# Reordered loads, later operands and GpSimd sums in a fast-matrix-multiply kernel on eight cores

### Which function is being tuned?

```python
def reference(x, itok_B_4_50, itok_B_1_7, L0_cond_A, L0_cond_B, L1_cond_weight, L1_cond_bias, ...):
    # layer 0: x is (8, 512, 2048), rank 16
    B_req = B[adapter_ids]; A_req = A[adapter_ids]
    Bx = jnp.einsum('bni,bri->bnr', x, B_req)
    x = x + jnp.einsum('bnr,bor->bno', Bx, A_req)
    # layer 1: weight is (2048, 2048), rank 16
    base = jnp.einsum('bsi,oi->bso', x, weight) + bias
    low = jnp.einsum('bsi,bri->bsr', x, a_sel)
    delta = jnp.einsum('bsr,bor->bso', low, b_sel)
    x = x + base + scale[:, None, None] * delta
```

### Which lines change?

The weight's first chunk is loaded ahead of x, and the loads of x past the second piece wait until GpSimd has issued the gather of A0. The first chunk is rounded in one piece and not in four. The gather of layer 1's matrix waits for nothing more, and later loads of weights are put one place forward. TensorE makes the first part of z right after the first product. S3, S2, S1 and S4 are rounded in halves; S1 and S4 are summed by GpSimd. The first strip's late products run in the order T2, T3, T4, T1, B22, with the first two of their operands where S4 goes afterwards. G is turned between two tiles of a product. In the last strip the low-rank updates of C12 and C22 stand between tiles of the last product.

```diff
             sp.dma_start(ids[:].rearrange("p a b -> p (a b)"), ids_in).then_inc(ids_landed, 16)
+            sp.dma_start(first_raw[:], w_t[early_chunk(0)]).then_inc(first_landed, 16)
             load_x(0, 0)
-            sp.dma_start(first_raw[:], w_t[early_chunk(0)]).then_inc(first_landed, 16)
             load_x(0, 1)
+
+            sp.wait_ge(gather_issued, 1)
             load_x(0, 2)
             load_x(0, 3)
...
             pool.wait_ge(ident_ready, 1)
-            pool.wait_ge(x11_landed[1], 16)
+            nc.gpsimd.memset(issued[:], 0.0).then_inc(gather_issued, 1)
             pool.indirect_dma_start(adp[:, 2].rearrange("p k r -> p (k r)"), None, a1_in,
...
+                if s == 0:
+
+                    for half in range(2):
+                        k = slice(half * KQ // 2, (half + 1) * KQ // 2)
+                        pool.wait_ge(s_summed, sums_until(S2, 1))
+                        nc.gpsimd.tensor_tensor(a11[:, k], a22[:, k], a11[:, k], ALU.add).then_inc(s_summed, 1)
+                    for half in range(2):
+                        k = slice(half * KQ // 2, (half + 1) * KQ // 2)
+                        nc.gpsimd.tensor_tensor(a12[:, k], a12[:, k], a22[:, k], ALU.subtract).then_inc(s_summed, 1)
...
-        LATE_ORDER = [[T2, T3, T1, T4, B22]] + [[T2, T1, B22, T3, T4]] * (STRIPS - 1)
+        LATE_ORDER = [[T2, T3, T4, T1, B22]] + [[T2, T1, B22, T3, T4]] * (STRIPS - 1)
...
             first()
+            pe.wait_ge(down_ready, 2)
+            z_part(z_banks[0], xa11, 0, HX, True).then_inc(z1_begun, 1)
             early(1)
             early(2)
             early(3)
-            pe.wait_ge(down_ready, 2)
-            z_part(z_banks[0], xa11, 0, HX, True).then_inc(z1_begun, 1)
             early(4)
-            early(5)
             pe.wait_ge(a12_ready, UNITS)
...
                 for k in tiles:
+                    if turn is not None and k == KQ // 2:
+                        turn_g(turn)
...
-                        product(d, late_slot(s, i), xa22, fresh=False, tiles=range(KQ // 2))
+                        product(d, late_slot(s, i), xa22, fresh=False, tiles=range(0, 1))
                         turn_g(STRIPS + s)
-                        last = product(d, late_slot(s, i), xa22, fresh=False, tiles=range(KQ // 2, KQ))
+                        product(d, late_slot(s, i), xa22, fresh=False, tiles=range(1, 5))
+                        rank_c12_c22(s)
+                        last = product(d, late_slot(s, i), xa22, fresh=False, tiles=range(5, KQ))
```

More of the change, by code:

```diff
@@ L104, in two_adapter_layers @@
         warm, _ = sb("warm", [P, 2])
+        issued, _ = sb("issued", [P, 1])
         ids, _ = sb("ids", [P, 3, 3], I32)
@@ L182, in two_adapter_layers @@
         z2_seeded = sem("z2_seeded")
-        z_done = sem("z_done")
-        z0_rounded = sem("z0_rounded")
-        z0_ready = sem("z0_ready")
+        z_done = [sem(f"z_done{half}") for half in range(2)]
+        z0_rounded = [sem(f"z0_rounded{half}") for half in range(2)]
+        z0_ready = [sem(f"z0_ready{half}") for half in range(2)]
         c_copied = sem("c_copied")
@@ L189, in two_adapter_layers @@
         c_ready = sem("c_ready")
-        cross_done = sem("cross_done")
-        z1_rounded = sem("z1_rounded")
-        z1_ready = sem("z1_ready")
+        cross_done = [sem(f"cross_done{half}") for half in range(2)]
+        z1_rounded = [sem(f"z1_rounded{half}") for half in range(2)]
+        z1_ready = [sem(f"z1_ready{half}") for half in range(2)]
         product_done = sem("product_done")
@@ L236, in early_slot @@
         def early_slot(j):
-            return w_ops[:, ring(j) if j < len(EARLY) - 1 else 0]
-        def early_slot_free(j):
-            return j - OPS + 1 if j < len(EARLY) - 1 else j - 1
+            return w_ops[:, ring(j)]
         def early_bank(j):
@@ L251, in two_adapter_layers, with sums_until @@
         S_OPERANDS = [(xs3, a21), (xs2, a22), (xs1, a11), (xs4, a12)]
+        SUM_ORDER = [(i, half) for i in range(4) for half in range(2)]
+        def sums_until(i, half):
+            return SUM_ORDER.index((i, half)) + 1
         LATE = 5
         T2, T1, B22, T3, T4 = range(LATE)
-        LATE_ORDER = [[T2, T3, T1, T4, B22]] + [[T2, T1, B22, T3, T4]] * (STRIPS - 1)
-        slots = [w_ops[:, 2], w_ops[:, 1], w_ops[:, 0], ops_a12[:, 0], ops_a12[:, 1],
-                 ops_x[:, 0], ops_x[:, 1]]
+        LATE_ORDER = [[T2, T3, T4, T1, B22]] + [[T2, T1, B22, T3, T4]] * (STRIPS - 1)
+        first_slots = [ops_s4[:, 0], ops_s4[:, 1]]
+        slots = [w_ops[:, 0], w_ops[:, 1], w_ops[:, 2], ops_a12[:, 0], ops_a12[:, 1], ops_x[:, 0], ops_x[:, 1]]
         quads = [quads0, quads1]
@@ L278, in late_slot @@
         def late_slot(s, i):
-            return slots[late_nth(s, i) % len(slots)]
+            n = late_nth(s, i)
+            return first_slots[n] if n < 2 else slots[(n - 2) % len(slots)]
         def late_banks(s):
@@ L310, in load_quads @@
                 if s == 1:
-                    sp.wait_ge(s_ready, S1 + 1)
+                    sp.wait_ge(s_ready, 2 * (S1 + 1))
+                    sp.wait_ge(t_ready, 1)
+                    sp.wait_ge(t_summed, 4)
                 else:
@@ L348, in _ @@
             load_raw(5)
+            load_raw(6)
             load_x(2, 0)
             load_x(2, 1)
-            load_raw(6)
+            load_raw(7)
             load_x(2, 2)
             load_x(2, 3)
-            load_raw(7)
+            load_raw(8)
             load_x(3, 0)
             load_x(3, 1)
-            load_raw(8)
+            load_raw(9)
             load_x(3, 2)
             load_x(3, 3)
-            load_raw(9)
             sp.dma_start(bias_sb[:], bias_t).then_inc(bias_landed, 16)
@@ L375, in _ @@
             load_quads(1)
-            for i in range(STAGE, STRIPS):
+            for i in range(STAGE, STRIPS - 1):
                 store_c11(i)
-            for s in range(STRIPS):
+            load_quads(2)
+            store_c11(STRIPS - 1)
+            for s in range(1, STRIPS):
                 if s + 2 < STRIPS:
                     load_quads(s + 2)
-                if s:
-                    store_late(s - 1)
-            store_late(STRIPS - 1)
+                store_c21(s - 1)
+                store_c12_c22(s - 1)
+            store_c12_c22(STRIPS - 1)
+            store_c21(STRIPS - 1)
             for i in range(STAGE):
@@ L493, in round_t @@
                     act.wait_ge(t_summed, 4 * s + (2, 1, 0, 3, 4)[i])
[L494 to L497, removed]
+                if n < 2:
+                    for half in range(2):
+                        act.wait_ge(z_done[half], 1)
+                        act.wait_ge(cross_done[half], 1)
+                elif n < 5:
+                    act.wait_ge(product_done, 12 + n)
+                elif n < 7:
+                    act.wait_ge(product_done, 2 * STRIPS)
+                    act.wait_ge(A0_s4_copied, 1)
+                elif n < 9:
+                    act.wait_ge(s_ready, 2 * S4 + n - 6)
                 else:
@@ L542, in _ @@
             nc.scalar.copy(warm[:, 1:2], warm[:, 0:1])
[L543 to L546, removed]
+            round_first()
+            round_a11(0)
+            round_A0(0)
+            for u in range(1, UNITS):
                 round_a11(u)
-                if u == 1:
-                    round_A0(0)
+            round_down(0)
+            round_down(1)
             round_w(1)
+            round_A0(1)
@@ L564, in _ @@
             round_w(5)
             round_up1()
+            save_p1(2)
+            round_w(6)
             save_p1(3)
[L567 to L570, removed]
+            round_w(7)
             save_p1(4)
-            round_w(7)
+            round_z0(0)
+            round_s(S3, 0)
+            round_s(S3, 1)
+            round_c()
+            round_w(8)
@@ L573, in _ @@
             save_p1(5)
-            round_w(8)
-            round_z0(0)
-            round_s(S3)
+            round_w(9)
             save_p1(6)
-            round_w(9)
-            round_c()
+            round_z1(0)
             round_a22(0)
+            round_w(10)
             save_p1(7)
-            round_w(10)
             round_a22(1)
-            round_z1(0)
             round_w(11)
+            round_s(S2, 0)
+            round_w(12)
             round_g(0)
-            round_w(12)
-            round_s(S2)
+            round_z0(1)
@@ L589, in _ @@
+            round_s(S2, 1)
+            round_w(13)
+            round_z1(1)
+            act.wait_ge(bias_landed, 16)
             round_g(1)
-            round_w(13)
-            act.wait_ge(bias_landed, 16)
             stage_c11(0)
             seed_p1(4)
-            round_z0(1)
+            round_w(14)
             round_g(2)
-            round_w(14)
             stage_c11(1)
             seed_p1(5)
-            round_s(S1)
-            round_z1(1)
+            round_t(0, T2)
+            seed_u1(0)
@@ L603, in _ @@
             seed_p1(6)
-            round_t(0, T2)
-            seed_u1(0)
```

(165 more changed lines are left out.)

125 lines of the change are left out of this document (50 added, 75 removed).

### What did one profiled run look like?

The page is one execution under the profiler, slowest core; times in us unless marked ns, Lnnn a source line. Parts: engine busy times, 40 slices in busy tenths (PEclk is TensorE's granted clock), DMA queues, the critical chain, the costliest instruction groups (busy, mean ns, idle before and its releaser), DMA issues.

```text
span 214.4 us, 3769 instructions; the slowest of 8 cores (211.4 to 214.4 us)
## 1 busy us (share of the span) xinstructions
PE 200.9 (94%) x1512; PEld 191.3 (89%) x1512; DVE 151.9 (71%) x180; ACT 102.3 (48%) x164; POOL 24.6 (11%) x32
## 2 busy tenths in 40 slices
PE   7929998999799999999997999999999999999993
PEld 5819998988699899999996999999999999999993
DVE  1329723969997998888999987879678776863102
ACT  2318626579255844926463653443533633642001
POOL 3023100056100005002003002010010020000000
PEclk9997999999999999999999999999999999999999
DMA  4994899957692129229039093770860940100102
GB/s 61 291 301 118 232 236 340 328 136 277 214 308 107 52 37 374 79 40 355 24 66 393 20 339 117 207 262 2 246 223 1 281 186 24 52 0 24 52 0 73
DMA packets 16465, 34.73 MB, mean 162 GB/s; under 512 B 1952, under 2 KB 10144, under 8 KB 16384
## 3 DMA queue, kind: packets, MB, share of 16 engines
q1 hardware_dynamic: 16240, 33.58, 49.7%
q0 software_dynamic: 208, 0.92, 1.6%
HBM read 30.29 MB, written 4.19 MB: 161 GB/s over the span
## 4 chain that ended last, share of the span: by engine, by line
PE 42%; DVE 8%; issue 3%; ACT 1%; DVEq 0%
PE bank L974 14%; PE bank L976 13%; PE bank L978 13%; DVE quads L792 3%; DVE ops_x L660 2%; PE bank L987 1%; DVE w_raw L792 1%; DVE ops_a L660 1%; PE bank L1021 1%; DVE w_ops L660 1%; ACT ops_a L501 0%; ACT ops_x L501 0%; DVEq L68 0%; DVE up L660 0%; DVE gt L742 0%
## 5 line engine op out<-in xcount | busy, mean ns | idle before, releaser
L974 PE MATMUL bank<-xa,w_ops 128*128 128x272 f32 (+1 forms) x144 | 41.9, 291 | 0.7 <-DVE w_ops L660 0.7
L978 PE MATMUL bank<-xa,w_ops 128*128 128x272 f32 (+1 forms) x144 | 41.3, 287 | 0.0
L976 PE MATMUL bank<-xa,w_ops 128*128 128x272 f32 (+1 forms) x144 | 41.3, 287 | 0.0
L974 PE MATMUL bank<-xs,w_ops 128*128 128x256 f32 (+1 forms) x120 | 34.7, 289 | 0.0
L978 PE MATMUL bank<-xs,w_ops 128*128 128x256 f32 (+1 forms) x120 | 34.2, 285 | 0.0
L976 PE MATMUL bank<-xs,w_ops 128*128 128x256 f32 (+1 forms) x120 | 34.2, 285 | 0.0
L974 PEld LDWEIGHTS bank<-xa,w_ops 128*128 128x128 f32 x144 | 27.1, 188 | 1.5 <-DVE w_ops L660 1.1
L660 DVE TENSOR_TENSOR w_ops<-w_raw,w_ops 128x1024 fp32r<-128x1024 f32 x18 | 22.7, 1265 | 7.6 <-ACT w_ops L417 6.5
L976 PEld LDWEIGHTS bank<-xa,w_ops 128*128 128x128 f32 x144 | 27.2, 189 | 0.0
L978 PEld LDWEIGHTS bank<-xa,w_ops 128*128 128x128 f32 x144 | 27.1, 188 | 0.0
L968 POOL TENSOR_TENSOR quads<-quads,ident 128x128 f32<-128x128 f32 x16 | 12.1, 757 | 109.3 <-DMA quads<-w_t 109.3
(11 more groups left out here) (116 smaller groups left out, 450.4 us busy)
## 6 DMA issues: line engine op xcount, KB each, us to landing
quads<-w_t SPq DMA_DIRECT2D x32, 512.0 KB, 6.5
w_raw<-w_t SPq DMA_DIRECT2D x15, 512.0 KB, 6.2
x_raw<-x_t SPq DMA_DIRECT2D x16, 256.0 KB, 9.9
out_t<-stage SPq DMA_DIRECT2D x32, 128.0 KB, 4.6
first_raw<-w_t SPq DMA_DIRECT2D x1, 512.0 KB, 6.2
ids<-ids_in SPq DMA_DIRECT2D x1, 4.5 KB, 2.2
adp<-ba_in,rows POOLq DMA_INDIRECT x1, 11.6
ids_up<-ids_in SPq DMA_DIRECT2D x1, 2.2 KB, 11.1
```

Source lines behind the costliest of these rows:

```text
L974: nc.tensor.matmul(bank_[:, at_], op[:, 0, k], x_op[:, k, 0, at_], start=fresh and k == 0, stop=False, skip_group_check=not fresh)
L976: nc.tensor.matmul(bank_[:, at_], op[:, 0, k], x_op[:, k, 1, at_], start=False, stop=False, skip_group_check=not fresh)
L978: return nc.tensor.matmul(bank_[:, at_], op[:, 1, k], x_op[:, k, 0, at_], start=False, stop=stop and k == KQ - 1, skip_group_check=not fresh)
```

### How long did it take before?

| what | us |
| --- | --- |
| time, median of 3 runs (lowest to highest) | 218.07 (217.66 to 218.84) |
| the profiled execution's own time | 216.23 |
| its span on the slowest core | 214.4 |
| TensorE matmul busy | 200.9 (94%) |
| VectorE busy | 151.9 (71%) |
| ScalarE busy | 102.3 (48%) |
| GpSimd busy | 24.6 (11%) |

### What was predicted before the run?

TensorE was taken to bound the kernel almost everywhere, VectorE second. Gains of 3.8 + 1.4 + 1.2 + 0.3 = 6.7 us, less new waits, left 6 us off 218.07: 212.0 us, range 208.5 to 215.0.

### Faster or slower?

Slower: a run takes 2.4% more time than it did.

The changed kernel takes 223.22 us (median of 4 runs, 222.24 to 223.95), the kernel before 217.87 us (median of 4 runs, 216.74 to 218.84). The ratio is 1.0237, with a 95% interval of 1.0188 to 1.0285: the change makes it 5 us slower. In some executions one die shows a lower granted clock and the time is longer, whatever the kernel; the ratios leave these out, and where a profile was of that kind its waits are read on a core of the other die.

What follows compares the result with a forecast made beforehand.

Steps and rivals of the forecast that it cites:

- The start: Before the first product: A0 arrives about as TensorE's warm-up ends, closing a 4.1 us wait; 3.8 us gained.
- new waits: TensorE reaching later operands some 5 us sooner: waits of 0.5 to 1 us for second gather, weights' ring or VectorE.
- The clock: Stretch of 14.1 us after the wait for A0, at granted clock 0.89: most of its loss goes, 1.4 us gained.
- the old wait: TensorE's 4.1 us wait for A0 after its warm-up, in the kernel before; expected to go.
- VectorE's relief: Second strip, 105 to 120 us: four sums (5 to 6 us) leave VectorE, TensorE's wait for G shrinks 1 to 1.5 us.
- The end: Last strip: updates put into the last product give a few tenths, 0.3 us in the sum.
- The way to the other side: First late strip: GpSimd's sums take 24 us, TensorE stands 8 us, 219.4 us; slower by over 0.5% given 0.06.

### Why was the prediction wrong?

The forecast was 212.0 us, 6 us faster. Measured was 223.22 us, 5 us slower (ratio 1.0237, 1.0188 to 1.0285). Two steps failed, each for about half of the 11 us between them: the move of four sums to GpSimd, counted as a relief, cost 5.3 us (223.22 against 217.94 us with the sums put back), and the rest of the change, the start above all, counted at over 5 us before new waits, gave nothing (217.94 against 217.87 us).

**The main cause is GpSimd's four sums, which slow VectorE beside them.** With S1 and S4 summed by VectorE again and everything else of the change kept, the kernel took 217.94 us, 1.0029 times the time before. With those sums alone moved to GpSimd in the kernel before, it took 222.24 us, 1.0235 times. With four GpSimd subtractions that nothing reads beside VectorE's own sums, it took 222.96 us, 1.0278 times. While GpSimd worked, VectorE's sums and subtractions of two SBUF tensors of 1024 columns took 2.60 to 3.20 us in the changed kernel and not 1.22 us. Four of them took 11.8 us and not 4.9 us, 6.9 us more, and the four sums taken off VectorE had taken 5.2 us in the kernel before (1.20, 1.22, 1.49 and 1.28 us). So VectorE came out 1.7 us poorer (its busy time over the whole span: 153.4 against 151.9 us), and all of the slowing fell within 13.4 us in which TensorE wanted G from it twice. TensorE, on the slowest core, stood 1.5 us and 3.4 us for it and then worked at a mean clock of 0.55 for 3.8 us, 1.7 us more by estimate. All eight cores of the changed kernel had one or both of these waits, 1.9 to 4.9 us in all, and none had them with the sums put back.

The Trainium skill, in SBUF — State Buffer, section Who interferes with whom, says that a VectorE instruction with two SBUF inputs contends with a GpSimd instruction that reads SBUF, since its second input comes through a read interface that the two engines share. The same page of the Trainium skill, in its section Summary: rules for kernel authors, says that of two such instructions the second to issue is blocked until the first finishes. With the first of these the runs agree: VectorE's two-SBUF-input subtractions went from 1.22 to about 3 us, those with one input in PSUM stayed at 0.42 us, and ScalarE's casts of the same size stayed at 1.05 us. The second is not shown here, only compatible: GpSimd's 13.4 us less VectorE's own 4.9 us leaves an estimate of 2.1 us for each GpSimd sum, as if the two engines took turns, but no run timed a GpSimd sum of that size with VectorE idle.

Point by point:

- *The start.* The forecast: with fewer loads ahead of A0's gather, TensorE does not wait for A0, and 3.8 us of waiting and 1.4 us of slow clock are gained. That held for the first product: it began at 12.10 us and not at 15.90 us, and ran at full clock. It failed as a term of the sum. With the start alone put into the kernel before, the ratio was 0.9966 (0.9922 to 1.0010), a gain of 0.7 us that is not clear of zero. The loads and gathers behind the first product did not come earlier by as much as their readers did: there, 2.3 us were given back in a wait for the second product's weights and 2.2 us at 38 us, behind a gather whose data came at 34.4 us, and some 3 us in the slow clock behind these two waits. In the changed kernel the sixth product began at 36.05 us against 35.33 us before, with only the second part of z (x projected down to the adapters' rank), 2 us of work, done ahead of it in addition. New waits had been put at 0.5 to 1 us; on the slowest core they were 3.5 us for that chunk and 2.8 us for C, and on the other seven 4.2 to 8.2 us for C. This C, the projection of A0, had become wanted two products sooner, while its copy still stood behind the rounding of three chunks. With the copy put ahead of them that wait was gone and the kernel took 221.20 us, 2 us less, which is not clear of noise (ratio to the kernel before 1.0117 to 1.0227, against 1.0188 to 1.0285).
- *The clock.* The forecast counted the slow stretch behind the old wait as a gain and charged nothing for the new waits. Each new stand of about 3 us was followed by a slow stretch (0.65, 0.68 and 0.55 of full clock), by estimate 4.8 us in all against 1.5 us before.
- *VectorE's relief.* This is the step that turned the sign. The forecast took 5 to 6 us of sums off VectorE and expected 1 to 1.5 us less waiting for G in the second strip. The price of the sums on GpSimd (bounded at 24 us, measured 13.4 us) stood in it as time on GpSimd alone, judged harmless because S1 is wanted late; in the sum, what they do to VectorE was put at nothing. Measured, VectorE had more to do and not less, and TensorE got new waits of 1.5 and 3.4 us. The 1.4 us wait for the second strip's G did go in the changed kernel. But it was also gone with the sums put back on VectorE, and it was still 1.6 us with the sums alone on GpSimd, so VectorE's relief is not what removed it.

  The sign of it was in the kernel before. The forecast priced a sum on VectorE at 1.49 us and 128 columns on GpSimd at 757 ns, and both figures hold the toll already. VectorE's sum of 1.49 us, at 83.49 us, ran while GpSimd was busy, and GpSimd's two sums of 128 columns there took 1.4 us each; where GpSimd came just ahead of VectorE its sum took 0.46 us, and VectorE's operation beside it 1.50 us. With GpSimd idle, VectorE's took 1.20 to 1.23 us:

```profile
82.50 2.80 POOL L968 TENSOR_TENSOR quads<-quads,ident 128x128 f32<-128x128 f32 x2 [25.44 <-DMA quads<-w_t]
98.67 0.46 POOL L968 TENSOR_TENSOR quads<-quads,ident 128x128 f32<-128x128 f32 x1 [13.37 <-DMA quads<-w_t]
98.71 1.50 DVE L660 TENSOR_TENSOR ops_x<-quads,ops_x 128x1024 fp32r<-128x1024 f32 x1
```

- *The end.* A few tenths were forecast. From the end of TensorE's last update to the end of the span it was 2.7 us (219.43 to 222.10) against 3.4 us (210.97 to 214.40) before. The same 0.7 us stands between the other profiles with the new ending (2.7 to 2.8 us) and without it (3.4 to 3.5 us), so this term held and was a little larger; no run timed it alone.
- *The way to the other side* that the forecast named (the sums hold back S1, hold back the second strip's loads and slow VectorE, 219.4 us) was nearer than the forecast, and the last of its three reasons was the true one: with GpSimd's results unread, so that nothing waited for them, the kernel was as slow. It was too low because it kept the whole gain of the start.

What stays open: why the data of the gather of the second `up` table (layer 1's) are first read only at 33.4 to 34.9 us in every kernel here, though it is issued at 19.6 to 22.0 us. In the changed kernel the DMA engines were busy all the time from 24.0 to 32.6 us at 190 GB/s, and from 32.6 to 36.0 us at 365 GB/s. No run took that transfer away.

### What carries over to other kernels?

Before work moves to an idle engine, ask what the two engines share, not only whether the idle one has the time: here 13.4 us of sums on an engine that was 11% busy slowed its neighbour by 6.9 us, more than the 5.2 us that the work had cost there. A trace of the kernel before can show it: compare the same operation on the one engine with the other busy and with it idle, and do not price by a mean or a maximum that mixes the two. A hole closed at the start is worth something only if the next operands also come earlier, so follow the operands of the next products to their landing times, and each operand that becomes wanted sooner to its place in the queue of the engine that makes it, before the hole is counted. And price a new wait of TensorE with the slow stretch behind it: three waits of about 3 us cost another 4.8 us here, by estimate.

### What did the runs show of the hardware?

- A VectorE sum or subtraction of 1024 fp32 columns with both inputs in SBUF took 1.20 to 1.23 us with GpSimd idle, and 2.6 to 3.4 us beside GpSimd sums of 1024 columns whose inputs lie in SBUF. One of 2048 columns went from 2.29 to 4.49 us.
- With one input in PSUM it wasn't slowed (0.42 us for 16 x 256 in both cases), and neither were ScalarE's casts of 1024 columns (1.05 us).
- A GpSimd sum of 1024 columns took 3.1 to 3.4 us on average beside a busy VectorE (four in 13.4 us in the changed kernel and with the sums alone moved, in 12.3 us with unread results).
- A short GpSimd sum costs as well: beside one of 128 columns (0.46 us), VectorE's operation took 1.50 us.
- After TensorE stood for 3.4 us in the changed kernel, up to 78.24 us, the granted clock was 0.55 as a mean over the next 3.8 us, near the lower of its levels of 1.2 and 2.4 GHz.
